# Attention and feed-forward of one transformer layer: two phases of a program made one, with the feed-forward tiles laid over dead attention tiles

**Profile.** One profiled execution on the slowest core, in us unless ns is written; L12 is line 12 of the kernel. 1 busy time (PEld: TensorE's weight loads), 2 busy tenths in 40 slices (PEclk: granted clock), 3 DMA queues, 4 the chain that ended last, 5 costly groups with the idle time before them and its releaser, 6 DMA issues.

```text
span 1342.0 us, 23982 instructions
## 1 busy us (share of the span) xinstructions
PE 1202.2 (90%) x8214; PEld 810.8 (60%) x8214; DVE 733.8 (55%) x1229; ACT 657.3 (49%) x963; POOL 199.2 (15%) x236
## 2 busy tenths in 40 slices
PE   2898898898889889864899999999999999999996
PEld 1444444444444444432688787887877878878785
DVE  2466879796969797774333535326353353443533
ACT  3678878878887888651412323223232241322311
POOL 1423233333333333200000000000000000000000
PEclk8999999999999999987799999999999999999998
DMA  4355656676675846221910000000000000000000
GB/s 139 85 136 133 191 138 208 156 203 158 185 188 163 201 137 157 57 63 48 352 49 16 31 16 32 0 16 31 16 16 16 16 31 16 16 16 16 31 0 17
DMA packets 62667, 117.27 MB, mean 87 GB/s; under 512 B 8992, under 2 KB 14752, under 8 KB 62624
## 3 DMA queue, kind: packets, MB, share of 16 engines
q1 hardware_dynamic: 62624, 116.71, 30.8%
HBM read 46.42 MB, written 19.92 MB: 49 GB/s over the span
## 4 chain that ended last, share of the span: by engine, by line
issue 52%; POOL 0%; DVE 0%; POOLq 0%; DVEq 0%
POOL f_rstd L953 0%; DVE f_res L960 0%; POOLq L1053 0%; DVEq L965 0%; POOL f_minus_half L1051 0%; POOLq L84 0%
## 5 line engine op out<-in xcount | busy, mean ns | idle before, releaser
L1079 ACT ACTIVATE f_h_full<-f_layer_bank,f_scales 128x512 f32<-128x512 f32 x128 | 88.1, 688 | 354.6 <-PE f_layer_bank L1193 354.5
L1193 PE MATMUL f_layer_bank<-f_ha_hi,f_w_all 128*128 128x512 f32 x512 | 204.9, 400 | 2.8 <-DVE f_h_full L1121 2.3
L626 DVE TENSOR_TENSOR w_ring<-score_banks,keep 128x1024 int32<-128x1024 int32 (+1 forms) x192 | 191.5, 1039 | 26.7 <-PE score_banks L790 26.5
L1193 PE MATMUL f_layer_bank<-f_hb_hi,f_w_all 128*128 128x512 f32 x512 | 202.9, 396 | 0.0
L1193 PE MATMUL f_layer_bank<-f_ha_lo,f_w_all 128*128 128x512 f32 x512 | 202.2, 395 | 0.0
L1193 PE MATMUL f_layer_bank<-f_hb_lo,f_w_all 128*128 128x512 f32 x512 | 202.1, 395 | 0.0
L480 ACT ACTIVATE w_ring<-w_ring 128x1024 f32<-128x1024 f32 (+1 forms) x192 | 176.4, 919 | 34.9 <-DVE w_ring L626 34.6
L473 ACT ACTIVATE e_ring<-score_banks 128x1024 f32<-128x1024 f32 (+1 forms) x192 | 158.1, 876 | 35.6 <-PE score_banks L790 35.6
L617 DVE TENSOR_SCALAR e_ring<-e_ring 128x2048 f32<-128x2048 f32 (+1 forms) x96 | 101.0, 1052 | 112.1 <-ACT e_ring L473 112.0
L353 POOL TENSOR_SCALAR_AFFINE_SELECT e_ring<-e_ring 128x512 f32<-128x512 f32 (+1 forms) x96 | 78.5, 818 | 315.4 <-DVE e_ring L617 311.3
L1193 PEld LDWEIGHTS f_layer_bank<-f_ha_hi,f_w_all 128*128 128x128 f32 x512 | 96.2, 188 | 34.4 <-DVE f_ha_lo L1113 6.5
(11 more groups left out here) (116 smaller groups left out, 1794.1 us busy)
## 6 DMA issues: line engine op xcount, KB each, us to landing
piece<-in_wf SPq DMA_DIRECT2D x44, 256.0 KB, 2.8
wf_copy<-piece SPq DMA_DIRECT2D x44, 256.0 KB, 2.9
ky_stack<-ky_hi SPq DMA_DIRECT2D x64, 128.0 KB, 2.6
ky_stack<-ky_lo SPq DMA_DIRECT2D x64, 128.0 KB, 2.7
k_stack<-k_hi SPq DMA_DIRECT2D x64, 128.0 KB, 2.6
k_stack<-k_lo SPq DMA_DIRECT2D x64, 128.0 KB, 2.6
f_w_all<-wf_copy SPq DMA_DIRECT2D x2, 4096.0 KB, 25.7
f_x_turn<-x SPq DMA_DIRECT2D x9, 512.0 KB, 3.3
```

What stands on the lines that cost most here:

```text
L626: nc.vector.tensor_tensor(w_ring[:, t % RING, 2 * i:2 * i + 2, 0:cols].bitcast(I32), pair_banks(w_pair(t, i), cols).bitcast(I32), keep[:, ...
L1079: nc.scalar.activation(h_full[m % 2][:], f_bank[m % RING][:], ACT.Gelu, scale=scales[:, 1 + layer, m:m + 1]).then_inc(gelu_done, 1)
L1193: mm = nc.tensor.matmul(out, left.bitcast(dt), right.bitcast(dt), start=first and n == 0, stop=last and n == 1)
```

**Starting point.**

| | us |
|---|---|
| kernel before, median of 3 runs | 1345.96 (1344.07 to 1350.18) |
| the profiled execution, its own time | 1343.71 |
| its span in the profile | 1342.0 |
| TensorE busy in the span | 1202.2 (90%) |
| VectorE busy | 733.8 (55%) |
| ScalarE busy | 657.3 (49%) |
| GpSimd busy | 199.2 (15%) |
| mean granted TensorE clock | 0.972 of full speed |

**Reference program.**

```python
def attn(x, w_qkv, w_ky, w_proj):            # 16 heads of 16 features
    q, k, v = split_heads(x @ w_qkv.T);  k_y = split_heads(x @ w_ky.T)
    L, L_y = q @ k^T * scale, q @ k_y^T * scale
    agg = sum(exp(clip(L_y, -15, 15)) * mask, -1) + EPS
    r = log(abs(L) + EPS) - log(agg + EPS)
    w = softplus(r) * mask
    return merge((w / (sum(w, -1) + EPS)) @ v) @ w_proj.T

def ffn(x):                                  # 256 -> 1024 -> 1024 -> 1024 -> 256
    h = silu((x @ w1.T) * s1) * ((x @ w2.T) * s2)
    h = gelu((h @ h1.T) * t1)
    h = gelu((h @ h2.T) * t2)
    return (h @ w3.T) * s3

x = layernorm(x + attn(x)); return layernorm(x + ffn(x))
```

**Modification.** The two blocks become one function `program` with one block for all engines, and the barrier between them is gone. SBUF is laid out by hand: a zone for tiles that live on, a zone for attention tiles that are dead when the last exponentials are summed, a zone for those that are dead when the last weighted sums are made, and the feed-forward tiles over both of the latter. The feed-forward takes its banks from the eight of the attention. SyncE issues the loads of the feed-forward weights after its last attention transfer to the stacks, once the readers of the first dead zone are done. The first feed-forward batch is written out ahead of the loop, and its input is transposed in beat 2 of the last attention slot. The work that is left of batches 6 and 7 (flip, division, transposes, projection, residual, norm) is set between the steps of this first batch.

```diff
     with ExitStack() as ctx:
-        def sb(name, shape, dt=F32):
-            return ctx.enter_context(nc.sbuf_tensor(name, shape, dt))
+        to_the_end, until_y_ends, until_w_ends, second = {}, {}, {}, {}
+        at = nc.sbuf_base + -nc.sbuf_base % 32
+        END_ZONE, Y_ZONE, SHARED = 23 * 1024, 80 * 1024, 185 * 1024 - 128
+
+        def place(zone, start, size):
+            zone["at"], zone["end"] = start, start + size
+
+        place(to_the_end, at, END_ZONE)
+        place(until_y_ends, at + END_ZONE, Y_ZONE)
+        place(until_w_ends, at + END_ZONE + SHARED - W_ZONE, W_ZONE)
+        place(second, at + END_ZONE, SHARED)
+
+        def put(zone, name, shape, dt):
+            size = 4 * math.prod(shape[1:])
+            here = zone["at"]
+            zone["at"] = here + size + -size % 32
+            assert zone["at"] <= zone["end"], name
+            return nc.alloc_sbuf_tensor_at(name, shape, dt, offset=here)
+
+        def kept(name, shape, dt=F32):
+            return put(to_the_end, name, shape, dt)
+
+        def of_y(name, shape, dt=F32):
+            return put(until_y_ends, name, shape, dt)
+
+        def of_w(name, shape, dt=F32):
+            return put(until_w_ends, name, shape, dt)
+
+        def of_ff(name, shape, dt=F32):
+            return put(second, "f_" + name, shape, dt)
 
...
+        v_aug = [of_w(f"v_aug{t}", [P, TI, HU, SW]) for t in range(2)]
+
+        e_ring = of_y("e_ring", [P, E_RING, QUAD, T])
+        w_ring = of_w("w_ring", [P, RING, QUAD, T])
...
+        w_all = of_ff("w_all", [P, FF_TOTAL], F32R)
+        f_w = {n: w_all[:, at:at + kt * cols].rearrange("p (k m) -> p k m", k=kt) for n, (at, kt, cols) in FF_COLS.items()}
+        xt_hi, xt_lo = of_ff("xt_hi", [P, DT, T], F32R), of_ff("xt_lo", [P, DT, T], F32R)
+        x_turn = of_ff("x_turn", [P, TI, D])
+        scales, s3 = of_ff("scales", [P, 4, FT]), of_ff("s3", [P, 2, D])
+        silu = [of_ff(f"silu{i}", [P, T]) for i in range(2)]
+        h_full = [of_ff(f"h_full{i}", [P, T]) for i in range(2)]
+        ha_hi, ha_lo = of_ff("ha_hi", [P, FT, T], F32R), of_ff("ha_lo", [P, FT, T], F32R)
+        hb_hi, hb_lo = of_ff("hb_hi", [P, FT, T], F32R), of_ff("hb_lo", [P, FT, T], F32R)
+        x_res, f_res = of_ff("x_res", [P, TI, D]), of_ff("res", [P, TI, D])
+        f_stats, f_mv = kept("f_stats", [P, TI, 6]), kept("f_mv", [P, TI, 2])
+        f_var_eps, f_rstd = kept("f_var_eps", [P, TI]), kept("f_rstd", [P, TI])
...
+        f_bank = [score[:, 2 + i, :] for i in range(F_RING)]
+        f_out = [score[:, i, :] for i in range(2)]
+        f_turn = [acc[:], misc[:]]
...
+            slot(Unit(BATCH - 1, 0), output=BATCH - 3, first_in_loop=True, check="last")
             slot(Unit(BATCH - 1, 1), project=False, divide=BATCH - 2, norm=BATCH - 3)
-            slot(Unit(BATCH, 0), y=False, project=False, out=BATCH - 2)
-            slot(Unit(BATCH, 1), y=False, project=False, w=(0, 1, 2), before=(False, True), divide=BATCH - 1, norm=BATCH - 2)
-            slot(Unit(BATCH + 1, 0), y=False, project=False, w=NONE, before=(False, False), out=BATCH - 1)
-            slot(Unit(BATCH + 1, 1), y=False, project=False, w=NONE, before=(False, False), norm=BATCH - 1)
+            slot(Unit(BATCH, 0), y=False, project=False, output=BATCH - 2, total=True)
+            slot(Unit(BATCH, 1), y=False, project=False, w=(0, 1, 2), before=(False, True), divide=BATCH - 1, norm=BATCH - 2, final=True)
 
         def sums_of(t, y, w, before):
...
+            def load_feed_forward():
+
+                sp.wait_ge(e_summed, BEATS * UNITS)
+                sp.wait_ge(v_sum_ready, UNITS)
+                sp.wait_ge(piece_compared, PIECES)
+                sp.wait_ge(wf_copied, 16 * PIECES)
+                for g in range(2):
+                    sp.wait_ge(q_stacked[g], 32 * UNITS)
+                    sp.wait_ge(ky_stacked[g], 64 * UNITS)
+                sp.dma_start(x_turn[:], x1[0]).then_inc(f_turn_in, 16)
+                for n, (at, kt, cols) in FF_COLS.items():
+                    there = w_all[:, at:at + kt * cols].rearrange("p (n c) -> p n c", c=PIECE)
+                    sp.dma_start(there.bitcast(F32), wf[at // PIECE:(at + kt * cols) // PIECE].rearrange("n p c -> p n c")
+                                 ).then_inc(f_w_in[n], 16)
+                    if n == "w1":
+                        sp.dma_start(scales[:], a["scales"]).then_inc(f_consts_in, 16)
+                    if n == "w2":
+                        for i in range(2):
+                            sp.dma_start(s3[:, i, :], a["s3"].partition_broadcast(P)).then_inc(f_consts_in, 16)
...
             stack_ky(Unit(0, 0), 0)
             run(slot, sp.Fori)
+            load_feed_forward()
+            sp.wait_ge(w_summed, BEATS * UNITS)
+            load_chunk(0)
+            store_x1(BATCH - 2)
+            load_res(BATCH - 1)
+            store_x1(BATCH - 1)
             sp.wait_ge(x1_stored, 16 * BATCH)
-            sp.wait_ge(wf_copied, 16 * PIECES)
+            with sp.Fori(1, BATCH) as c:
+                load_chunk(c)
+                store_chunk(c - 1)
+            store_chunk(BATCH - 1)
+            sp.wait_ge(stored, 16 * BATCH)
 
         @block.gpsimd
...
+            def chunk(c, first):
+                for m in range(FT):
+                    gated(c, m)
+                    if m > 0:
+                        gate_hi(c, m - 1)
+                gate_hi(c, FT - 1)
+                for layer in (1, 2):
+                    for m in range(FT):
+                        gelu(c, layer, m)
+                        if first and layer == 1 and m == 0:
+                            copy_sums(Unit(BATCH, 1), 0, (False, True))
+                        if first and layer == 1 and m == 1:
+                            keep_att(Unit(BATCH, 1), 0, False)
+                        if first and layer == 1 and m in (4, 5):
+                            turn_keep(BATCH - 1, m - 4)
+                        if layer == 2 and m in (3, 4):
+                            f_turn_hi(c + 1, m - 3, f_turn)
+
+            def slot(k, y=True, project=True, w=ALL, before=(True, True), x=None, output=None, check=None, final=False, **_):
...
+            def attention_tail(layer, m):
+
+                if (layer, m) == (1, 0):
+                    reach(dve, res_made, 2 * BATCH - 2)
+                    norm_statistics(nc, dve, BATCH - 2, norm_tiles)
+                if (layer, m) == (1, 1):
+                    norm_apply(nc, dve, BATCH - 2, norm_tiles)
+                if (layer, m) == (1, 2):
+                    normalise(BATCH - 1)
+                if (layer, m) == (1, 6):
+                    residual(BATCH - 1, 0)
+                if (layer, m) == (1, 7):
+                    residual(BATCH - 1, 1)
+                if (layer, m) == (2, 0):
+                    reach(dve, res_made, 2 * BATCH)
+                    norm_statistics(nc, dve, BATCH - 1, norm_tiles)
+                if (layer, m) == (2, 2):
+                    norm_apply(nc, dve, BATCH - 1, norm_tiles)
...
             run(slot, dve.Fori)
+            dve.wait_ge(f_consts_in, 48)
+            chunk(0)
+            with dve.Fori(1, BATCH) as c:
+                chunk(c, c - 1)
...
+            def sum_differences():
+                take_misc((total_made, 1))
+                pe.wait_ge(ones_made, 1)
+                pe.wait_ge(differ_added, PIECES // STEPS + 1)
+                nc.tensor.matmul(misc[0:1, 0:STEPS], ones[:, 1:2], differ_sum[:], start=True, stop=True).then_inc(differ_summed, 1)
...
+            def attention_tail(layer, m):
+
+                if (layer, m) == (0, 1):
+                    flip_sums(Unit(BATCH, 1), 0, (False, True))
+                if (layer, m) in ((0, 4), (0, 5)):
+                    turn(BATCH - 1, m - 4)
+                if (layer, m) in ((0, 6), (0, 7)):
+                    project_out(BATCH - 1, m - 6)
+
+            def chunk(dt, c, first):
+                pe.wait_ge(f_turned_lo, 2 * c + 2)
+                for m in range(FT):
+                    for n, name in enumerate(("w1", "w2")):
+                        g = 2 * m + n
+                        reach(pe, (silu_done, gate_done)[n], FT * c + m - 1)
+                        if m == 0:
+                            pe.wait_ge(f_w_in[name], 16)
+                        for kt in range(DT):
+                            mm = both(dt, f_bank[g % F_RING], f_w[name][:, kt, P * m:P * m + P],
+                                      xt_hi[:, kt, :], xt_lo[:, kt, :], kt == 0, kt == DT - 1)
+                        mm.then_inc(f_ready, 1)
+                for layer, (name, hi, lo) in enumerate((("h1", ha_hi, ha_lo), ("h2", hb_hi, hb_lo))):
+                    pe.wait_ge(f_w_in[name], 16)
+                    for m in range(FT):
+                        n = FT * layer + m
+                        if n < F_RING:
+                            pe.wait_ge(gate_done, FT * c + FT - 1 + n // 2)
+                        else:
```

(173 more changed lines are left out.)

407 lines of the change are left out of this document (115 added, 292 removed).

**Forecast.** TensorE was taken to bound the feed-forward but idle at the seam between phases. 32.7 us saved there + 2 for the clock - 4.5 for attention work in batch 0 = 30 us off 1345.96, or 1316 us, range 1309 to 1324.

**After the run.** Run time went down by 2.6%.

The changed kernel takes 1309.59 us (median of 4 runs, 1306.3 to 1316.58) against 1345.74 us of the kernel before (4 runs, 1344.07 to 1350.18). The ratio is 0.9735, 95% interval 0.9702 to 0.9768: 36 us faster. Run once more beside three of its edits it took 1309.45 us against 1344.44 us, ratio 0.9747 (0.9727 to 0.9768), 35 us faster.

The account below looks back on a forecast made before the run.

Parts of the forecast that it names:

- Weights can be issued early and land before they are read: Phase seam: weights issued about 586 us instead of 637.15; gated layer's there near 594, first deep layer's near 606, before being read.
- The chain comes off the path: Seam, 608.3 to 645.2 us: serial chain leaves the path, first layer matmul starts near 612.5, 32.7 us saved.
- 4 us between the last sum and the first layer matmul: Seam: 4 us allowed for the last halves, the register load and the branch before the first layer matmul.
- That gap can lower the clock again, so only half of 4 us is won: Feed-forward start: no long idle or first weight waits, some 4 us; half counted, as the 4 us gap can lower the clock.
- 4.5 us for the attention's rest inside batch 0: First feed-forward batch: two half projections and 12 transposes cost TensorE 5.5 us, about 1 us filling a wait between layers.
- The strongest way to the other side: Every batch: new tile and bank places or doubled code cost 5 us in each of eight, ending at 1356; slower 0.02.

**Why the prediction was right.**

It forecast 1316 us with 1309 to 1324, and the kernel takes 1309.6 us, 0.6 us inside the lower end of that range: the direction and the mechanism held, and the gain of 36 us was forecast as 30. Two terms of its sum were off the same way, by 3.6 and 1.7 us. The main cause of the outcome is that a serial stretch of 36.9 us between the last weighted sum and the first feed-forward matmul, in which TensorE had nothing but the end of two batches to do, shrank to 0.62 us. What filled it (norm, division, transposes and projection of the last two batches, then the transfer of the weights) now lies under other work. With both parts (the chain and the load of the weights) put back in their old order, in the same single program, the kernel took 1345.37 us against 1344.84 us of the kernel before.

- **"Weights can be issued early and land before they are read": right.** They went out 21 to 24 us ahead of the last sum's end, and no layer matmul of the changed kernel waited for one. The forecast took from one window of 10 us, with a DMA share of 0.47, that the attention's own transfers were ending there. One mean can't show that, but narrower windows of the same profile do: 0.69 in 588 to 590 us, 0.03 in 590 to 592 and at most 0.04 from there to 608. With the weights issued only after the last sum the kernel took 1317.9 us, 8.5 us more: 5.3 us of waiting and 3.2 us in the first batch, by the low clock and the second weight's wait. With the chain already out of the way, the early load is thus a quarter of the gain.
- **"The chain comes off the path": right, and it is the larger part.** With the chain done in one piece ahead of the first batch, weights still early, the kernel took 1332.9 us, 23.5 us more. Of this, some 4.4 us are not the chain's own work: from the last weighted sum to the end of the last residual's matmuls it took 24.9 us there (612.33 to 637.24), and 20.5 us (613.37 to 633.83) in the kernel with both parts in their old order, where no weights were being moved. A store of 512 KB had queued behind the weights and behind the next batch's input, and a load of 512 KB waited for it. So the change had one more condition that the prediction did not name: the last batch's load must not be on the critical path while the weights move. In the changed kernel the same store and load are issued at 633.6 and 636.3 us, when the weights are in, and the residual that needs them runs at 652.0.
- **"4 us between the last sum and the first layer matmul": the term that was mis-sized.** It was 0.62 us in three profiles of three, because the input is transposed and split in the last attention beat, and only VectorE's last half is left; the register load and the branch are not seen in that time. Of the 36.9 us, 36.3 went and not 32.7. This is 3.6 of the 6 us by which the forecast missed; 0.2 of it is a slip, as 608.3 + 4 is 612.3 and not 612.5.
- **"That gap can lower the clock again, so only half of 4 us is won": wrong.** With 0.62 us idle the granted clock stayed at 1.00 across the seam (in the faster of the two profiles from 592 us on), so the first batch no longer lost anything at its start. Its gated layer took 14.7 us (608.00 to 622.66) and not 18.4 (645.23 to 663.61): 3.7 us were won where the forecast counted 2.
- **"4.5 us for the attention's rest inside batch 0": right in size, with one reason wrong.** The rest (two half projections and 12 transposes) lies in the first of the two layers of 128 matmuls of that batch, whose start and end (the start of the layer behind it) are these, of the kernel before and of the changed kernel's faster profile, the latter with the two half projections:

```profile
663.61 0.39 PE L1193 MATMUL f_layer_bank<-f_ha_hi,f_w_all 128*128 128x512 f32 x1
...
693.48 0.39 PE L1193 MATMUL f_layer_bank<-f_hb_hi,f_w_all 128*128 128x512 f32 x1
```

```profile
622.66 0.40 PE L1160 MATMUL score_banks<-f_ha_hi,f_w_all 128*128 128x512 f32 x1
...
650.03 1.89 PE L1140 MATMUL misc_bank<-wp,att_t 128*128 128x256 f32 x8
...
655.47 1.89 PE L1140 MATMUL misc_bank<-wp,att_t 128*128 128x256 f32 x8
...
657.01 0.58 PE L1160 MATMUL score_banks<-f_hb_hi,f_w_all 128*128 128x512 f32 x1
```

That is 34.4 us (622.66 to 657.01) instead of 29.9 (663.61 to 693.48), 4.5 more. By their durations the instructions make 5.6 us (0.60 three times, 1.89 twice). The forecast set the difference of about 1 us down to a wait between two layers that they would fill; the kernel before shows no idle time of TensorE between these two layers. The durations overlap what comes next: the matmuls behind each of the five start after 0.35 us three times and after 1.5 us twice. With the clock's part, the first batch grew by 0.8 us (87.2 to 88.0), where the forecast's two terms give 2.5.
- **Left out of the sum:** the last attention slots now hold the sum of weight differences and the turned input, some 1 to 2 us more; and from the second feed-forward batch to the end every profile of the single program is about 1.3 us shorter (608.3 against 609.6), for which no experiment was made. It is spread out: the six batches behind the first take 85.41 to 85.58 us each instead of 85.61 to 85.63, which makes some 0.9 us in all, and from the start of the last batch to the end it is 95.5 us instead of 95.9. The two omissions about cancel.
- **The strongest way to the other side did not come.** The second feed-forward batch took 85.6 us before (732.42 to 818.04) and 85.6 us after (695.98 to 781.56), so neither the new places nor the longer code slow a batch.

The two costs are nearly additive: 8.5 and 23.5 us alone make 32.0, and with both parts in their old order it is 35.9 us (1345.37 against 1309.45). But the load is not late in the same way in both. With the chain strewn, the weights were issued 1.6 us after the last sum; with both parts in their old order they were issued 28.7 us after it, when the chain was over. A load issued at the last sum under a chain of 20 us was not run, so how much of the load's cost would be hidden by the chain alone is open.

The Trainium skill, "DMA: Bandwidth & Descriptors", section "Queues, rings and completion order", says that each DMA engine takes the descriptors of a ring in ring order. This agrees with the store of 512 KB that took 11.6 us from issue to landing behind the weights, and 2.6 us elsewhere (median of the three such stores around the seam of the kernel before). "TensorE: Matmul & The Clock Gate" of the Trainium skill, Part 1, has TensorE fall to half its clock when idle. The profiles of the seam agree: 0.50 at the first layer matmuls after a gap of 5.96 us, and 1.00 after one of 0.62 us.

**What to carry to other kernels.**

Where two phases meet, measure from the last instruction of the limiting engine in the one to its first in the other. What lies in it is the most that can be won, and a chain in it can be strewn between the steps of the next phase's first unit, where it costs about its own busy time on that engine (here 4.5 us for a chain of 20.5). The missing barrier was worth nothing measurable here, together with the new places and the doubled code; what counted was the order, that is, that the next phase's loads and first unit could begin. A large early load shares its queue with the small transfers behind it, so check that none of them is waited for while it moves.

**What the runs showed of the hardware that was not expected.**

TensorE's clock in the last attention slots fell to 0.50 in both kernels, for a stretch that differs between executions: about 592 to 606 us in one profile of the changed kernel and 584 to 591 in the other, with the same instructions. In both, TensorE had waited for a copy of the stacks just before (2.63 us up to 591.11, 2.67 us up to 583.58), and in the first of the two the clock fell during the wait of 2.01 us that came next. But no long wait is needed: in the run with the weights late and in the one with the chain in one piece the clock first fell at 576 to 578 us, before the wait for the copy, and in the 15 us ahead of that no single wait of TensorE was above 0.9 us. What starts and ends these stretches stays open. While they last, half a projection takes 3.78 us instead of 1.99. Together with the attention ahead of it (582 to 591 us up to the last copy, in eight profiles) this spread is as large as several of the terms above. A difference of two single profiles (27.2 us here) can thus be 9 us off that of the medians (36.2 us), and cutting the profiles at common points is what separates the two.
